# Sorting both halves' expert rows in the second feed-forward, and moving half of the late softmax sums to ScalarE

## The diff under test

Both halves' experts go through sorted tiles; only the shared expert stays dense, one unit for each half. Each half has its own HBM pages, tables, tile buffers and semaphores. The schedule now has half 0's routing behind the first feed-forward, its scatters among its shared expert and half 1's attention, then 15 tiles of half 0 with half 1's routing and scatters among them, 15 tiles of half 1 with half 0's combination among them, and half 1's shared expert last. Only the shared expert's up weights are split into high and low parts (one split in place of nine), and the bulk load of the eight experts' up weights is gone. Apart from that, the softmax sums of the odd steps from 17 on (eight steps) are taken by ScalarE's exponential as an accumulated output, in place of a reduction on VectorE.

```diff
-    def tile_items(lag=2):
-        for j in range(TILES + lag):
-            if j < TILES:
+    def tile_items(behind, lag=2):
+        for i in range(2 * TILES + lag):
+            p, j = divmod(i, TILES)
+            if i < 2 * TILES:
                 if j % TG == TG - 2 and j // TG + 1 < TGROUPS:
-                    schedule.append(("gT", j // TG + 1))
-                schedule.append(("upt", j))
-            if j >= lag:
-                schedule.append(("dnt", j - lag))
+                    schedule.append(("gT", p, j // TG + 1))
+                schedule.append(("upt", p, j))
+                schedule.extend(behind.get(("upt", p, j), []))
+            if i >= lag:
+                done = ("dnt", *divmod(i - lag, TILES))
+                schedule.append(done)
+                schedule.extend(behind.get(done, []))
...
-    AHEAD = 7
-    ahead_of_tiles = [(3, 0, E)] + [(3, 0, e) for e in range(AHEAD)]
-    behind_tiles = [(3, 1, E)] + [(3, 0, e) for e in range(AHEAD, E)]
-    units = expert_units(0) + expert_units(1) + ahead_of_tiles + behind_tiles
+    shared = [(3, p, E) for p in range(2)]
+    units = expert_units(0) + expert_units(1) + shared
...
+    summed_by_scalar = range(early - 1, STEPS, 2)
...
-    rest = add_second_units(ahead_of_tiles, rest, units[unit_at[ahead_of_tiles[0]] - 1], [("gT", 0)])
...
-    tile_items()
-    add_second_units(behind_tiles, [], None, [])
-    summed = schedule.index(("down", *units[-2]))
-    schedule.insert(summed, ("comb",))
+    rest = add_units(expert_units(1), rest + [
+        [("consts",)], [("stats", 2, 0)], [("wT", 1, 1), ("xhat", 2, 0)], [("b2", 1, 1), ("xT", 2, 0)],
+        [("q1", 0)], [("s1", 0), ("s1exp", 0)], [], [], [("pT1", 0)], [("o1", 0), ("stats", 3, 0)],
+        [("xhat", 3, 0)], [], [("k1", 1), ("xT", 3, 0)], [("r1", 0)],
+        [("logits", 3, 0), ("lexp", 3, 0), ("xbias", 3, 0)], [("top", 3, 0), ("hot", 3, 0)]])
...
+    schedule += [*ups[0:2], ("down", *units[2 * E - 1]), ("stats", 2, 1), ("rank", 0), *ups[2:4], *parts_a[0:2],
+                 ("xhat", 2, 1), *scatters(0), ("xT", 2, 1), ("q1", 1), ("s1", 1), ("s1exp", 1),
+                 ("tiles", 0), ("pages", 0), *parts_a[2:4], ("v1", 1), ("tau", 0), ("pT1", 1), ("bias", 0),
+                 ("weights", 3, 0), ("o1", 1), ("stats", 3, 1), ("wT", 3, 0), ("xhat", 3, 1), ("gT", 0, 0),
+                 ("b2", 3, 0), ("xT", 3, 1), ("down", *shared[0])]
+    tile_items({
+        ("upt", 0, 1): [("r1", 1)],
+        ("dnt", 0, 0): [("logits", 3, 1), ("lexp", 3, 1)],
+        ("dnt", 0, 1): [("top", 3, 1)],
+        ("dnt", 0, 2): [("hot", 3, 1)],
+        ("upt", 0, 5): [("rank", 1), *scatters(1)],
+        ("dnt", 0, 3): [("tiles", 1)],
+        ("dnt", 0, 4): [("pages", 1)],
+        ("dnt", 0, 5): [("xsplit", 3, 1)],
+        ("dnt", 0, 6): [("xbias", 3, 1)],
+        ("dnt", 0, 8): [("bias", 1)],
+        ("upt", 0, 13): [("tau", 1)],
+        ("dnt", 0, 12): [("weights", 3, 1)],
+        ("upt", 0, 14): [("gT", 1, 0)],
+        ("dnt", 1, 2): [("wT", 3, 1)],
+        ("dnt", 1, 4): [("b2", 3, 1)],
+        ("dnt", 1, 9): [("comb", 0)],
+    })
+    add_second_units(shared[1:], [], None, [])
+    schedule.insert(schedule.index(("down", *shared[1])), ("comb", 1))
...
-            load(we1[:, 0, :], t["L1_ffn_Ws1"], "we1")
-            load(we1[:, 1:], t["L1_ffn_We1"].rearrange("e c h -> c e h"), "we1")
+            load(we1[:], t["L1_ffn_Ws1"], "we1")
...
+            for p in range(2):
+                sp.wait_ge(tile_e_ready, p + 1)
...
+                if p == 1:
+                    wait_read(sp, ("down", 1, 1, E - 1))
+                for k in range(2):
+                    sp.wait_ge(scattered[p][k], 16 * (HB - 1))
+                load_w1(p, range(0, TG))
+                for k in range(2):
+                    sp.wait_ge(scattered[p][k], 16 * HB)
...
+                        if i in summed_by_scalar:
+                            act.wait_ge(recip_ready, i - 1)
                         for h in range(HG):
+                            total = {"accum_out": sum0[:, 1, h:h + 1]} if i in summed_by_scalar else {}
                             last = nc.scalar.activation(p0[i % 4][:, h, :], ps(("s0", i))[:, SK * h:SK * (h + 1)],
-                                                        ACT.Exp, bias=negmax[:, 1, h:h + 1])
+                                                        ACT.Exp, bias=negmax[:, 1, h:h + 1], **total)
...
-                    link(nc.vector.tensor_reduce(sum0[:, j % 2, :], p0[j % 4], AX, ALU.add))
+                    if j not in summed_by_scalar:
+                        link(nc.vector.tensor_reduce(sum0[:, j % 2, :], p0[j % 4], AX, ALU.add))
```

More of the change, by code:

```diff
@@ L134, in add_second_units @@
         return rest
-    def one_by_one(items):
-        return [[item] for item in items]
     schedule += [("ctxT", 0), ("split", "w_v", 0), ("split", "w_v", 1), ("ctxT", 1)]
@@ L176, in flamingo_kernel @@
     n_tail = 3 - len(tail)
[L178 to L204, removed]
@@ L206, in flamingo_kernel, with scatters @@
     for items in rest:
         schedule.extend(items)
-    tile_items()
-    add_second_units(behind_tiles, [], None, [])
-    summed = schedule.index(("down", *units[-2]))
-    schedule.insert(summed, ("comb",))
+    def scatters(p):
+        return [("scatter", p, i) for i in range(HB)]
+    ups, parts_a = [("up", *shared[0], c) for c in range(HC1)], parts_of(shared[0])
+    schedule += [*ups[0:2], ("down", *units[2 * E - 1]), ("stats", 2, 1), ("rank", 0), *ups[2:4], *parts_a[0:2],
[3 more added lines that the diff above has]
+                 ("b2", 3, 0), ("xT", 3, 1), ("down", *shared[0])]
@@ L385, in flamingo_kernel @@
             v0 = sb1("v0", [SK, B, H, DH])
-        we1 = sb("we1", [C, E + 1, HID1])
-        we1_hi, we1_lo = sb("we1_hi", [C, E + 1, HID1], F32R), sb("we1_lo", [C, E + 1, HID1], F32R)
+        we1 = sb("we1", [C, HID1])
+        we1_hi, we1_lo = sb("we1_hi", [C, HID1], F32R), sb("we1_lo", [C, HID1], F32R)
+        w1_first = sb("w1_first", [C, TILES * HID1])
+        rows_first = sb("rows_first", [128, TILES, CW])
+        y_first = sb("y_first", [128, 2, HB, C])
         be1 = sb("be1", [E, HID1])
@@ L402, in flamingo_kernel @@
         slot_f = sb("slot_f", [128, 2, HB])
[L403 to L407, removed]
+        slots = [sb(f"slots{p}", [128, 2, HB], I32) for p in range(2)]
+        targets = [sb(f"targets{p}", [128, TILES], I32) for p in range(2)]
+        target_f = [sb(f"target_f{p}", [128, TILES]) for p in range(2)]
+        second = [sb(f"second{p}", [128, TILES]) for p in range(2)]
+        pad_f = [sb(f"pad_f{p}", [128, TILES]) for p in range(2)]
         free_row = sb("free_row", [128, TILES])
         skipped = sb("skipped", [128, E])
-        page_of = sb("page_of", [128, TILES], I32)
+        page_of = [sb(f"page_of{p}", [128, TILES], I32) for p in range(2)]
         page_f = sb("page_f", [128, TILES])
         past = sb("past", [128, TILES, E])
[L413 to L417, removed]
+        tile_ef = [sb(f"tile_ef{p}", [128, TILES]) for p in range(2)]
+        tile_e = [sb(f"tile_e{p}", [128, TILES], I32) for p in range(2)]
+        tile_hot = [sb(f"tile_hot{p}", [E, TILES]) for p in range(2)]
+        bias_t = [sb(f"bias_t{p}", [128, HC1, TILES]) for p in range(2)]
+        comb_w = [sb(f"comb_w{p}", [128, HB, 2]) for p in range(2)]
         hT = sb("hT", [128, 2, HC1, HALF])
@@ L426, in flamingo_kernel, with w1_tile @@
         oT = w_kv[:, :].rearrange("p (r c q) -> p r c q", r=2, q=128)
-        def w1_tile(j):
+        def w1_tile(p, j):
+            if p == 0:
+                return w1_first[:, HID1 * j:HID1 * (j + 1)]
             per = E * HID0 // HID1
@@ L435, in w1_tile @@
             return w1_after[:, HID1 * (j - 2 * per):HID1 * (j - 2 * per + 1)]
-        x_rows_wide = w_kv[:, 0:TILES * CW].rearrange("p (j c) -> p j c", c=CW)
-        x_rows = x_rows_wide[:, :, 0:C]
-        y_of = w_q[:, :].rearrange("p (k b c) -> p k b c", k=2, c=C)
+        x_rows_wide = [rows_first, w_kv[:, 0:TILES * CW].rearrange("p (j c) -> p j c", c=CW)]
+        x_rows = [rows[:, :, 0:C] for rows in x_rows_wide]
+        y_of = [y_first, w_q[:, :].rearrange("p (k b c) -> p k b c", k=2, c=C)]
         xsT = pT0_all[:].rearrange("p r h q -> p r (h q)")
@@ L442, in flamingo_kernel @@
             .rearrange("p (r c q) -> p r c q", r=RING, q=128)
-        xs_hbm = nc.dram_tensor("xs_hbm", (E * HALF + 128, CW), F32).ap()
-        ys_hbm = nc.dram_tensor("ys_hbm", (FREE + SLOTS, C), F32).ap()
+        xs_hbm = [nc.dram_tensor(f"xs_hbm{p}", (E * HALF + 128, CW), F32).ap() for p in range(2)]
+        ys_hbm = [nc.dram_tensor(f"ys_hbm{p}", (FREE + SLOTS, C), F32).ap() for p in range(2)]
         pT0_in_w_q = w_q[0:SK, :].rearrange("p (r h q) -> p r h q", r=2, q=128)
@@ L453, in flamingo_kernel @@
             "w1": tuple(w[:].rearrange("p e h -> p (e h)") for w in (w1, w1_hi, w1_lo)),
```

(171 more changed lines are left out.)

40 lines of the change are left out of this document (18 added, 22 removed).

## The program it belongs to

```
x = x + tanh(g_xattn[0]) * L0_xattn(layernorm(x), ctx_1024)      # 16 heads of 64
x = x + tanh(g_ffn[0])   * L0_ffn(layernorm(x))                  # 8 experts, hidden 256, top 2
x = x + tanh(g_xattn[1]) * L1_xattn(layernorm(x), ctx_1024)      # one head of 128
x = x + tanh(g_ffn[1])   * L1_ffn(layernorm(x))                  # below

def L1_ffn(x):
    logits = relu(xf @ Wr1 + br1) @ Wr2 + br2
    tg, ti = top_k(softmax(logits), 2)
    tg = softmax(tg / 2)
    out = silu(xf @ Ws1 + bs1) @ Ws2 + bs2                       # shared expert, hidden 512
    for e in range(8):
        h = silu(xf @ We1[e] + be1[e]) @ We2[e] + be2[e]         # expert, hidden 512
        out = out + sum(tg * (ti == e)) * h
    return out
```

## Where the time went without the edit

| | before |
|---|---|
| median of 3 runs | 299.46 us (299.1 to 299.56) |
| profiled execution, its own time / span | 300.07 us / 298.4 us |
| TensorE (PE) busy | 277.3 us, 93% |
| VectorE (DVE) busy | 191.3 us, 64% |
| ScalarE (ACT) busy | 166.7 us, 56% |
| GpSimd (POOL) busy | 96.2 us, 32% |
| granted TensorE clock | 1.00 throughout |
| chain that ended last | PE 69%, DVE 17%, issue 5%, POOL 4% |

### One profiled run, no edit

One profiled execution on the slowest core, in us unless ns is written; L12 is line 12 of the kernel. 1 busy time (PEld: TensorE's weight loads), 2 busy tenths in 40 slices (PEclk: granted clock), 3 DMA queues, 4 the chain that ended last, 5 costly groups with the idle time before them and its releaser, 6 DMA issues.

```text
span 298.4 us, 6260 instructions
## 1 busy us (share of the span) xinstructions
PE 277.3 (93%) x2157; PEld 238.8 (80%) x2157; DVE 191.3 (64%) x607; ACT 166.7 (56%) x354; POOL 96.2 (32%) x144
## 2 busy tenths in 40 slices
PE   1899999799989999999999999997899999999996
PEld 0477876588878787898988898886679889999986
DVE  2798969578899998347758477636857722432206
ACT  2394339878867668333543543869326632566470
POOL 1167004558865433010661131100101710155520
PEclk9999999999999999999999999999999999999999
DMA  6791000079800000180000000000000157811132
GB/s 181 233 299 15 6 0 2 1 216 254 168 12 2 1 2 0 30 292 2 0 2 0 0 3 0 3 0 0 2 1 2 54 187 233 265 36 40 35 99 70
DMA packets 20430, 20.49 MB, mean 69 GB/s; under 512 B 2001, under 2 KB 14953, under 8 KB 20400
## 3 DMA queue, kind: packets, MB, share of 16 engines
q1 hardware_dynamic: 18992, 18.09, 21.7%
q0 software_dynamic: 1120, 1.88, 2.4%
q10 hardware_dynamic: 288, 0.13, 0.2%
HBM read 15.86 MB, written 4.24 MB: 67 GB/s over the span
## 4 chain that ended last, share of the span: by engine, by line
PE 69%; DVE 17%; issue 5%; POOL 4%; DMA 2%; ACT 2%; SPq 0%; DVEq 0%; POOLq 0%
PE bank L1258 12%; PE bank L1437 10%; PE bank L1231 7%; PE bank L1232 7%; PE bank L1233 7%; PE bank L1425 4%; PE bank L1418 4%; DVE xhat_sb L914 3%; PE bank L1216 3%; DVE sum_sb L851 3%; PE bank L1176 3%; POOL p_sb L649 2%; DMA ctx_tok_sb<-in_ctx 2%; PE bank L1187 2%; DVE negmax_sb L840 2%
## 5 line engine op out<-in xcount | busy, mean ns | idle before, releaser
L792 ACT ACTIVATE hT_sb<-bank,cols_sb 128x512 f32<-128x512 f32 x72 | 48.6, 689 | 53.0 <-PE bank L1233 52.6
L649 POOL TENSOR_TENSOR p_sb<-p_sb,recip_sb 128x480 f32<-128x480 f32 x32 | 31.6, 989 | 45.5 <-DVE recip_sb L854 45.5
L1153 DVE SCALAR_TENSOR_TENSOR x_sb<-bank,wts_sb,x_sb 128x128 f32<-128x128 f32 x96 | 27.1, 343 | 26.6 <-PE bank L1437 17.0
L1258 PEld LDWEIGHTS bank<-we_sb,hT_sb 128*128 128x128 f32 x320 | 37.1, 192 | 1.2 <-issue 0.5
L1258 PE MATMUL bank<-we_sb,hT_sb 128*128 128x128 f32 x320 | 37.9, 276 | 0.0
L701 POOL TENSOR_TENSOR rstd_sb<-veps_sb,minus_half_sb 128x4 f32<-128x4 f32 (+1 forms) x11 | 11.0, 999 | 66.5 <-DVE veps_sb L906 66.2
L1437 PE MATMUL bank<-w_sb,hT_sb 128*128 128x128 f32 x256 | 31.5, 276 | 0.0
L1437 PEld LDWEIGHTS bank<-w_sb,hT_sb 128*128 128x128 f32 x256 | 30.4, 192 | 1.2 <-issue 0.4
L802 ACT ACTIVATE p_sb<-bank,bias_t_sb 128x128 f32<-128x128 f32 x60 | 17.1, 371 | 16.3 <-PE bank L1418 16.3
L692 POOL DMA_INDIRECT ys_hbm<-w_kv_sb,targets_sb x15 | 14.4, 958 | 31.0 <-DVE w_kv_sb L823 30.7
L1187 PE MATMUL bank<-ident_sb,p_sb 128*120 128x128 f32 x128 | 19.7, 279 | 3.1 <-POOL p_sb L649 2.8
(11 more groups left out here) (217 smaller groups left out, 608.6 us busy)
## 6 DMA issues: line engine op xcount, KB each, us to landing
xs_hbm<-col_rows_sb SPq DMA_DIRECT2D x1, 2145.0 KB, 15.8
we_sb<-in_L_ffn_We SPq DMA_DIRECT2D x1, 2048.0 KB, 8.9
w_sb<-in_L_ffn_We SPq DMA_DIRECT2D x8, 256.0 KB, 3.7
w_after_sb<-in_L_ffn_We SPq DMA_DIRECT2D x7, 256.0 KB, 3.8
w_kv_sb<-in_L_xattn_w_kv SPq DMA_DIRECT2D x2, 512.0 KB, 6.9
w_sb<-in_L_ffn_w SPq DMA_DIRECT2D x1, 1024.0 KB, 9.3
w_kv_sb<-xs_hbm SPq DMA_DIRECT2D x15, 65.0 KB, 3.0
x_sb<-in_x SPq DMA_DIRECT2D x1, 512.0 KB, 7.5
```

Of the source, the lines that this page charges most:

```text
L649: nc.gpsimd.tensor_tensor(p0[j % 4], p0[j % 4], recip0[:, j % 2, :].unsqueeze(2) .broadcast_to([128, HG, SK]), ALU.mult).then_inc(probs_re ...
L792: nc.scalar.activation(hT[:, u % 2, c, :], ps(item)[:, :], ACT.Relu if n == 1 else ACT.Silu, bias=cols[:, col:col + 1]).then_inc(read(item ...
L1153: last = nc.vector.scalar_tensor_tensor(out=x[:, b, :], in0=ps(key)[:, C * i:C * (i + 1)], scalar=w, in1=x[:, b, :], op0=ALU.mult, op1=ALU ...
L1258: last = nc.tensor.matmul(ps(key)[:, C * i:C * (i + 1)], hT[:, unit_at[(n, p, e)] % 2, c, 128 * i:128 * (i + 1)], we2[:, e, c, :], start=( ...
```

## Forecast, written ahead of the run

The prediction took TensorE to set the pace in the changed stretch, from about 187 us to the tiles' end. It summed -51 + 29 + 1.5 + 15 - 2 - 1.5 = -9 us, about 290.5 us, range 284 to 297.

## On the chip

The edit cost 0.98% of the run time.

The changed kernel takes 302.81 us (median of 10 runs, 300.7 to 305.89), the kernel before 299.28 us beside it. The ratio is 1.0098, 95% interval 1.0067 to 1.0129: about 1% slower. Ratios are taken over the fast runs alone (the one of 305.89 us is a slow one), so they are not quite the quotient of the two medians. The profiled execution of after has a span of 301.3 us, that of before 298.4 us, so the two traces show the difference.

The account below looks back on a forecast made before the run.

Parts of the forecast that it names:

- all eight dense experts: Second feed-forward: eight dense experts of about 6.4 us each leave TensorE, 51 us removed.
- 1.5 us saved at the end: Behind the last tile: half 1's combination ends near where it did, with one dense unit less behind it; 1 to 2 us saved.
- Fifteen more tiles, a second rank and bias product: TensorE's added work: tiles of about 1.9 us each, some 29 us, and second rank and bias product about 1.5 us.
- Idle TensorE: From half 0's scatters to its first sorted rows: 13 to 15 us idle, one or two more before half 1's tiles.
- Sums on ScalarE: Softmax, where VectorE is the limit: eight sums of 0.65 us leave VectorE, counted as 2 us saved.
- The rival named in the forecast: Scatters, first loads and half 1's routing between tiles stall TensorE 26 us instead of 15; kernel 301 us; slower given 0.09.

## Afterwards

### Why the prediction was wrong

The forecast was 290.5 us (284 to 297), the kernel takes 302.8 us. What made it slower than before is that the change took TensorE's work away from a stretch whose length is then set by serial steps (scatters, tables on VectorE, loads of the sorted rows), and that TensorE, having stood idle there, does the next work at half clock (granted clock 0.50). With idle products (products whose results nobody uses) in the waits, the clock stays full and the same kernel takes 298.1 us, 0.5% below before in place of 1% above: the clock costs 4.7 us, and without it the kernel would have gained a little.

The forecast's sum failed at two steps. It took all eight dense experts as time saved, where seven lay on the path, and then counted the same unit again as 1.5 us saved at the end, which became 0.6 us longer: 6.4 + 1.5 + 0.6 = 8.5 us of the miss. And it put the half clock at nothing, where it slowed the work by about 6 us. It counted 5.5 us too much idle time, which took part of that back.

Point by point, by the two traces:

- **Dense experts removed, forecast -51 us: the step that failed first.** 6.4 us for each was right, but not all eight lie on the path. The eighth stood behind the tiles, where half 1's rows return through HBM at the same time and take as long. Taking that expert alone out of the kernel before gave 1.0 us, and the stretch behind the last tile fell only from 15.6 to 15.3 us. Seven are -44.6 us. The forecast also counted this unit a second time, as 1 to 2 us saved at the end; the end became longer, 16.2 us (285.1 to 301.3).
- **Fifteen more tiles, a second rank and bias product, forecast +30.5 us: right at full clock.** 0.89 + 0.89 us for a tile, as read. With the waits filled, TensorE's work from the end of the first feed-forward to the last tile is 77.1 us without the idle products (88.3 less 50 of 0.22 us); before it is 90.8 us, or 46.2 us without seven experts: 30.9 us more.
- **Idle TensorE, forecast 15 us: the kind right, the size too high.** Waits rose from 3.2 to 12.7 us, +9.5 us, the longest (4.8 us) for half 0's first rows. Working half 0's tables out earlier on VectorE brought those rows 2.3 us earlier and the kernel from 302.8 to 299.6 us.
- **Half clock, not in the sum at all.** The same work that takes 77.1 us at full clock took 82.9 us, about 6 us more (two up products 3.41 us for 1.79, a down product 1.61 us for 0.89). Filling the waits gave 4.7 us back. The forecast had read a clock of 1.00 throughout the profiled execution of before and taken it for granted, in a kernel that it expected to make idle for 15 us. It was not even certain in before: of 31 later runs of it, 19 show a mean clock of 1.000 and took 298.9 to 299.9 us, and 12 show 0.994 and took 298.7 to 301.9 us (median 301.2). The Trainium skill's page "TensorE: Matmul & The Clock Gate", section "HAM oscillation — how this bites in real kernels", describes this: a wait for a DMA between bursts of matmuls sends the array back to half rate, so that the next burst starts cold. This trace agrees in the slow burst behind the wait: 0.50, the 1.2 of 1.2 and 2.4 GHz, until the first two up products were through. It differs in the start: the clock fell as the 4.8 us wait began, and not in the course of it.
- **Sums on ScalarE, forecast -2 us:** -1.3 us in the attention's stage; that part alone measured 298.9 us beside 299.6 us, within its noise.
- **The first feed-forward, not forecast:** from its first to its last down product it takes 68.9 us (before 66.6 us), and 68.9 us again with the waits filled; the new schedule puts half 0's router among its units, and TensorE's waits there are 2.3 us (before 0.7 us). No run takes the router alone out.

The stretch from the end of the first feed-forward to the last tile, in before, after, and after with the waits filled:

```profile
188.70:282.84 94.14, 90.77 (x687) 82.79 (x687) 46.47 (x198) 52.30 (x113) 22.46 (x23) 1.00 0.22 68
```

```profile
189.50:285.11 95.61, 82.85 (x640) 76.44 (x641) 51.28 (x217) 45.17 (x140) 43.41 (x45) 0.91 0.46 142
```

```profile
188.90:279.31 90.41, 88.29 (x740) 83.23 (x739) 50.81 (x217) 45.27 (x140) 43.79 (x45) 1.00 0.48 150
```

The account: -44.6 + 30.5 + 9.5 + 6 - 1.3 + 2.3 + 0.6 (the longer end) = +3.0 us, and the spans differ by 2.9 us. The rival named in the forecast, longer stalls and 301 us, had the direction; the stall itself was shorter than thought, and the half clock behind it made the rest, so its number came near in part by luck. With waits filled and tables earlier together the kernel took 295.5 us (four runs).

Of the 6 us, the filling returned 5.2 us by these lines (95.6 to 90.4 us); the rest went into waits, which with the idle products come to 13.3 us in place of 12.8 us. What stays open: whether the late rows and the half clock add in full, and what the sums on ScalarE are worth on the whole kernel.

### What to carry to other kernels

Before work is taken off the busiest engine, ask of each piece whether that engine ends last there: a unit that only runs beside the return of data is nearly free (1.0 us for 6.4 us of work here), and the return stays when it goes. When a change is expected to leave TensorE idle for some microseconds, put into the sum the slow products behind the idle time, and try idle products in the waits as a cheap test of it. One profiled execution at full clock doesn't show that every run has it. When a table is what the next loads are issued from, its place in the order of the engine that makes it is part of the path.

### What the runs showed of the hardware

The clock fell as the 4.8 us wait began, behind 15 us (192 to 207 us) in which TensorE was busy for 10.3 us; it then stayed at 0.50 through the wait and nearly 9 us of work. In the kernel before with the sums alone moved, and in the one without the eighth expert, a wait of 1.83 us was followed by about three microseconds of work at 0.50, where the profiled execution of before stayed at 1.00 behind the same wait. Fifty products of 128x128 with the identity, about 0.22 us each, held the clock at 1.00 until TensorE's last products in the profiled execution. In the changed kernel, ScalarE's accumulated sums aren't free: each is followed by an accumulator read of 0.2 us (L784, 32 of them). And the load of 15 registers from a table on the queue that issues the loads took 1.4 to 1.6 us, twice for each half (L586 and the next line), in the path to half 0's rows.

```profile
L784 ACT ACTIVATION_READ_ACCUMULATOR p_sb<-bank,negmax_sb x32: 193/216/231, 81.2 to 114.8; 128x1 f32 x32
```

```profile
L586 SPq TENSOR_LOAD <-tile_e_sb x2: 1382/1496/1611, 203.5 to 236.3; - x2
```
